# Transformer layer on eight cores: 2 KB rows for x, later weights for the second head, a smaller memset

## The diff under test

Three things change. The load of a token tile is cut into pieces of 2 KB, where it had rows of 8 KB. GpSimd's queue issues the second head's weights only when tile 3 of x has landed, and SyncE's queue issues tile 6 only when those weights have landed. The memset of the augmented V (4608 columns) is cut to the one column of each of its 32 blocks that the product reads as ones.

```diff
             def load_x(t):
                 if t >= 4:
                     e.wait_ge(xn_done, t - 3)
+
                 e.dma_start(out=xstage[t % 4],
-                            in_=x_in[128 * t:128 * t + 128, :]
-                            ).then_inc(ld_x[t % 4], 16)
+                            in_=x_in[128 * t:128 * t + 128, :],
+                            max_dma_last_dim=2048).then_inc(ld_x[t % 4], 16)
...
             for t in range(9):
+                if t == 6:
+
+                    e.wait_ge(ld_w[1], 16)
                 load_x(t)
...
             for h in range(H):
                 p = h % 2
+                if h == 1:
+
+                    e.wait_ge(ld_x[3], 16)
                 if h >= 2:
                     e.wait_ge(qkv_done, 3 * (AT[(h - 2, 3)] + 1))
...
-            e.memset(Vaug, 1.0).then_inc(ones_set)
+            e.memset(Vaug.rearrange("p (k f) -> p k f", f=VW)[:, :, 128:129], 1.0
+                     ).then_inc(ones_set)
             x_statistics(4)
             x_norm(4)
```

## What the kernel has to compute

```python
def reference(x, w_qkv, w_out, weight, lora_A, lora_B, router_w):   # x [8, 2048, 2048] f32
    n = layernorm(x)
    q, k, v = split(n @ w_qkv)                      # 16 heads of 128
    attn = softmax(causal_mask(q / sqrt(128) @ k.T))
    x = x + layernorm((attn @ v) @ w_out)
    n = layernorm(x)
    w = top-2 of 8 experts, softmax(n @ router_w.T) normalised over the two
    y = n @ weight.T + 2 * sum_e w[e] * lora_B[e] @ (lora_A[e] @ n)     # rank 16
    return x + layernorm(y)
```

## Where the time went without the edit

| | before |
|---|---|
| median of 3 runs | 1467.16 us (1466.82 to 1486.35) |
| profiled execution | 1469.16 us, span of the slowest core 1467.6 us |
| TensorE (PE) busy | 1400.6 us, 95% |
| VectorE (DVE) busy | 628.1 us, 43% |
| ScalarE (ACT) busy | 508.8 us, 35% |
| idle of the projection's matmuls (L467) for DMA of weights | 14.1 us |
| chain that ended last | PE 90%, DMA 6%, SyncE's queue 1% |

### Its profile

One profiled execution on the slowest core, in us unless ns is written; L12 is line 12 of the kernel. 1 busy time (PEld: TensorE's weight loads), 2 busy tenths in 40 slices (PEclk: granted clock), 3 DMA queues, 4 the chain that ended last, 5 costly groups with the idle time before them and its releaser, 6 DMA issues.

```text
span 1467.6 us, 25653 instructions; the slowest of 8 cores (1454.7 to 1467.6 us)
## 1 busy us (share of the span) xinstructions
PE 1400.6 (95%) x8400; PEld 719.4 (49%) x8400; DVE 628.1 (43%) x1537; ACT 508.8 (35%) x881; POOL 40.9 (3%) x49
## 2 busy tenths in 40 slices
PE   2789999999999999999999999989999999999997
PEld 1345555555555555555555554544444444444443
DVE  5675233333333333333333333314343456566563
ACT  2224534434434344344335333532122122122121
POOL 0000000000000000000000001001000000000000
PEclk9999999999999999999999999999999999999999
DMA  9893615224134054044144148569931252243232
GB/s 246 189 192 74 90 34 59 40 45 61 26 55 65 18 63 63 19 65 59 23 66 57 24 59 125 91 109 160 203 97 61 86 101 87 87 101 115 87 101 86
DMA packets 181470, 124.45 MB, mean 85 GB/s; under 512 B 123360, under 2 KB 173152, under 8 KB 177248
## 3 DMA queue, kind: packets, MB, share of 16 engines
q1 hardware_dynamic: 128912, 79.79, 22.7%
q0 software_dynamic: 52432, 43.03, 21.7%
HBM read 119.67 MB, written 16.78 MB: 93 GB/s over the span
## 4 chain that ended last, share of the span: by engine, by line
PE 90%; DMA 6%; SPq 1%; DVE 1%; issue 1%; ACT 0%; another core or an unknown queue 0%; POOL 0%; DVEq 0%; ACTq 0%; POOLq 0%
PE PS L467 44%; PE PS L586 15%; PE PS L517 14%; PE PS L503 8%; PE PS L484 8%; DMA R<-wqkv 3%; DMA R<-R 1%; DMA R<-w_out 1%; PE PS L597 1%; PE PS L609 1%; SPq L299 1%; PE PS L445 0%; SPq L313 0%; DVE sst L789 0%
## 5 line engine op out<-in xcount | busy, mean ns | idle before, releaser
L467 PE MATMUL PS<-R 128*128 128x512 bf16 x3072 | 769.0, 381 | 16.7 <-DMA R<-wqkv 14.1
L897 ACT ACTIVATE R<-PS,cbuf 128x512 bf16<-128x512 f32 (+3 forms) x640 | 384.3, 621 | 518.1 <-PE PS L484 508.5
L467 PEld LDWEIGHTS PS<-R 128*128 128x128 bf16 x3072 | 289.8, 98 | 310.0 <-issue 23.8
L586 PE MATMUL PS<-R 128*128 128x512 bf16 x1024 | 231.4, 381 | 2.4 <-DMA R<-R 2.4
L517 PE MATMUL PS<-R 128*128 128x512 bf16 x1024 | 225.1, 381 | 6.7 <-DMA R<-w_out 5.6
L484 PE MATMUL PS<-R 128*128 128x512 bf16 (+3 forms) x640 | 202.2, 348 | 0.2 <-ACT R L897 0.2
L503 PEld LDWEIGHTS PS<-R 128*128 128x128 bf16 x2176 | 143.8, 99 | 61.8 <-issue 9.3
L503 PE MATMUL PS<-R 128*128 128x129 bf16 x2176 | 166.9, 221 | 4.8 <-DVE R L689 2.7
L517 PEld LDWEIGHTS PS<-R 128*128 128x128 bf16 x1024 | 100.0, 98 | 126.0 <-issue 8.6
L586 PEld LDWEIGHTS PS<-R 128*128 128x128 bf16 x1024 | 99.3, 98 | 118.9 <-issue 5.2
L689 DVE TENSOR_TENSOR R<-R,cbuf 128x128 bf16<-128x128 bf16 x256 | 56.5, 221 | 200.3 <-ACT R L897 197.0
(11 more groups left out here) (49 smaller groups left out, 453.6 us busy)
## 6 DMA issues: line engine op xcount, KB each, us to landing
R<-wqkv POOLq DMA_DIRECT2D x16, 1536.0 KB, 15.0
R<-x SPq DMA_DIRECT2D x16, 1024.0 KB, 9.4
R<-x SPq DMA_DIRECT2D x32, 512.0 KB, 5.2
out<-R SPq DMA_DIRECT2D x16, 1024.0 KB, 3.9
R<-w_out POOLq DMA_DIRECT2D x16, 512.0 KB, 12.8
R<-weightT POOLq DMA_DIRECT2D x8, 1024.0 KB, 41.2
R<-R SPq DMA_TRANSPOSE x152, 2.8
R<-ra POOLq DMA_DIRECT2D x1, 544.0 KB, 9.2
```

Source lines behind the costliest of these rows:

```text
L467: ins = e.matmul(to, wbf[:, w:w + 128], R1[:, x:x + 512], start=(c == 0), stop=(c == 15))
L586: e.matmul(to, x2T[t % 2][:, 128 * c:128 * c + 128], wT[:, 2048 * c + 512 * f:2048 * c + 512 * f + 512], start=(c == 0), stop=False)
L897: e.activation(slot(x)[:, o:512], bank(score_bank(x))[:, o:512], AF.Exp, bias=EBIAS, scale=1.0).then_inc(exp_done)
```

## Measured

The kernel needs nearly the same time, 0.27% more.

| | before | changed |
|---|---|---|
| median time | 1466.99 us (22 runs) | 1470.42 us (22 runs) |
| ratio to before | | 1.0027, 95% interval 1.0019 to 1.0035 |
| span of the slowest core in the profile | 1467.6 us | 1470.3 us |
| median span of the 8 cores in the profile | 1461.9 us | 1465.1 us |
| first unit's projection starts, median of the cores | 42.0 us | 35.5 us |

The change makes the kernel about 4 us slower, where I had forecast 1 to 3 us saved. The medians over the cores are read from each core's timeline in one profiled execution of each kernel; they point the same way as the time, which is that of the slowest core alone.

The account below looks back on a forecast made before the run. The prediction took transfers to bound the first 61 us and TensorE the rest. The second unit starts near 60 us instead of 61.13, the early wait given back at tile 6: 1 to 3 us saved, 1465 us, range 1455 to 1472.

Parts of the forecast that it names:

- the transfers of the first 50 us: Start of the kernel: two heads' weights and six tiles ahead of tile 6, 48 us of full engines.
- tile 6 to land near 53 us: Load of tile 6, waiting for both heads' weights: lands near 53 us, after second weights near 47 to 50 us.
- the copy of K to come about 6.5 us behind it: VectorE after tile 6 lands: statistics, norm and copy of K take about 6.5 us before the second unit.
- the first unit near 38 us: TensorE's first projection: starts near 38 us instead of 42, as the first weights land earlier.
- that early start: First unit near 38 us instead of 42; claimed to be given back by waiting for tile 6.
- The step that failed: Start of the second unit on TensorE: near 60 us instead of 61.13, after VectorE's copy of K.
- a share of 1.08: DMA engines until tile 6 is in: taken as full, at a share of about 1.08.
- 3.9 us for a tile of x: Loads of x: a 1 MB tile takes about 3.9 us, six tiles 23 us.
- The early part of the sum: First loads: the first head's weights land with tile 3 near 30 us.
- The rival: Loads of x: a 2 KB packet costs 150 ns, tile 6 lands some 6 us later, about 1472 us; no separate chance given.
- its 3.9 us on VectorE: Memset of the augmented V: its 3.9 us goes; no separate gain in the total given.

## Looking back

### Why the prediction was wrong

The prediction was 1 to 3 us saved. Measured is a loss of about 4 us: 1470.42 against 1466.99 us, ratio 1.0027 (1.0019 to 1.0035).

**The main cause.** The change holds tile 6 of x until the second head's weights are in, and those until tile 3 is in. Tile 6's statistics start at 53.8 us instead of 47.9 (median of the cores), and through the in-order queues of VectorE and ScalarE that stops TensorE for 11.84 us in the middle of the first unit (slowest core). The second unit then starts at about 64.6 us there, where it started at 61.13. With the wait ahead of tile 6 taken out of the changed kernel, the break falls to 4.11 us, the fifth unit starts at 104.6 us instead of 110.5, and the kernel takes 1466.03 us, a ratio to the kernel before of 0.9999 (0.9989 to 1.001). The wait doesn't cost by itself: it needs the order of ScalarE's queue and the late tile 3 beside it, and undoing either of these instead also takes the loss away, as told below.

**What was right.** I expected the transfers of the first 50 us to set when the second unit starts, tile 6 to land near 53 us, and the copy of K to come about 6.5 us behind it. On the slowest core tile 6 landed at 53.79 us, and the copy of K ended at 59.52 us, 5.7 us later. I expected the first unit near 38 us; it starts at 35.5 us in the median, and that early start is indeed given back.

**The step that failed.** I said that the second unit starts near 60 us, as soon as VectorE has copied K behind tile 6. The copy of K did end at 59.52 us. But the step takes for granted that TensorE has finished the first unit by then. It hadn't: in ScalarE's order the root of tile 6 comes ahead of the copy of tile 4's second half, and TensorE's transposes of tile 5 need that copy. So TensorE stopped after 36 of 48 matmuls, and when tile 6 was through, 12 matmuls and the transposes of tile 5 were still to do, the first 8 at the lower clock (3.62 us instead of 1.89; the kernel before paid about as much behind its own wait, with 8 in 3.01). They took until about 64.6 us. I had read VectorE's order and not ScalarE's; in the kernel before that order cost nothing, for tile 6 was in on time and TensorE ran through the first unit without a break. With that one root moved behind the copies and every transfer left as it was, TensorE ran through the first unit, then waited 10.01 us for the copy of K, started the second unit at 61.0 us on the slowest core, and the kernel took 1466.13 us, against 1470.42 us with the order as it is. That is the course that I had predicted. Its gain is not shown even so: the ratio to the kernel before is 0.9999 (0.9989 to 1.001), no change, where I had 1 to 3 us saved.

The Trainium skill says in "PSUM — Partial Sum Buffer", section "Engine vs sequencer instructions", that the queues of ScalarE and VectorE are strict first in, first out. The trace agrees: ScalarE stood 12.98 us at tile 6's root while TensorE waited for the copy behind it.

**Smaller errors of the sum.** I let the DMA engines run full until tile 6 was in, at a share of 1.08, which the rows that I named don't show: they have 1.12 and 1.11. With tile 6 issued only when the second weights had landed, the share fell to 0.75 from 40 to 50 us; with that wait taken out it was 1.11. I also took 3.9 us for a tile of x from the row of the output's stores. The page of the kernel before has another row for the loads of x:

```profile
R<-x SPq DMA_DIRECT2D x16, 1024.0 KB, 9.4
```

Tile 6 took 6.82 us from its issue. The early part of the sum was too slow by about as much (tile 3 was in at 27.2 us, where I had 30), so that the landing time came out right by luck.

**The rival.** I had named a dearer 2 KB packet as the way to end slower, with 1472 us. That is not the cause: the queue that carries x has 6144 more packets and takes 22.4% of the 16 engines' span, 22.7% before. With 2 KB rows alone the kernel took 1464.82 us (ratio 0.9994, 0.998 to 1.0007). Yet the rows have a part in the loss under the holds: with 8 KB rows and both holds the kernel took 1466.45 us (ratio to before 1.0005, 0.9995 to 1.0015). Tile 3 was in at 20 us instead of 27, so the second weights could be issued that much earlier, and TensorE's break, still 10.84 us long, ended 2.7 us earlier. The rows and the hold on the second weights also seem to do the same work twice: the first unit, which started at 42.0 us before, starts at 35.1 us with the rows alone, at 35.5 with the holds and 8 KB rows, and at 35.5 with both.

The Trainium skill says in "DMA: Bandwidth & Descriptors", section "Queues, rings and completion order", that a DMA engine takes turns between its queues by packets. What the traces show fits it: with the holds in place, 2 KB pieces bring tile 3 in at 27 us and 8 KB rows at 20 us, at nearly the same DMA share of 0.89 and 0.90 in the first 20 us. That the engines take turns is not itself shown by a run here.

**The memset.** It gave back its 3.9 us on VectorE, and most likely that was worth nothing: tile 4's statistics then waited 0.71 us for their load, and VectorE stood 8.95 us for tile 6 soon after. This is read from the trace; no run changed the memset alone. Nor was the hold on the second weights run alone. All that is known of these two is that the changed kernel without the wait ahead of tile 6, which has both, took 1466.03 us, and the kernel before with 2 KB rows alone, which has neither, 1464.82, and that neither time can be told from that of the kernel before.

### What to carry to other kernels

Before a load is moved later, look up its consumer on every in-order queue, and write down what stands behind it there: a late tile costs what it blocks, and here a wait inside a unit cost about 4 us more than a wait of much the same length at its end. When a hold makes one load wait for the landing of another, look at the DMA share of that stretch: if it falls, the hold wastes what it was to order. An early start is worth only what the next wait leaves of it, so follow the sum to the first unit that runs without waits.

### What the runs showed of the hardware that I had not expected

Pieces of 2 KB in place of rows of 8 KB cost the queue no engine time (22.4% and 22.7% of the span), but they shift the sharing between two queues. With nothing else changed, they brought the start of the first unit, which had waited for its weights, from 42.0 to 35.1 us. Under the holds, with the other queue carrying weights, the first 20 us moved 199 GB/s with 2 KB pieces and 245 GB/s with 8 KB rows, both at a share of about 0.9. The bytes are counted as they land, and the weights land as bf16, half of what is read (the page counts a head's 2048 x 384 weights as 1536 KB, 2 bytes each), so that a larger share for the weights shows as a lower rate.

The gain at about 110 us shows only in part at the end. With 2 KB rows alone the fifth unit starts 4.7 us earlier than before the change in the median, and the median span is 4.2 us shorter, both in one profiled execution of each kernel. Over all executions that the ratio counts, the median core is only 1.2 us shorter (1458.8 against 1460.0 us), and the time of the slowest core is 0.9994 of before, which is no change. The cores of one execution end up to 10 us apart (1453.8 to 1463.4 us), so a few us in one execution say little by themselves, and where the rest of the gain goes stays open.
